# Two-layer graph attention: score tiles and value products of the first layer issued tile by tile instead of chunk by chunk

**Profiler page.** One profiled execution on the slowest core, in us unless ns is written; L12 is line 12 of the kernel. 1 busy time (PEld: TensorE's weight loads), 2 busy tenths in 40 slices (PEclk: granted clock), 3 DMA queues, 4 the chain that ended last, 5 costly groups with the idle time before them and its releaser, 6 DMA issues. The chain is left out here.

```text
span 4924.0 us, 64232 instructions
## 1 busy us (share of the span) xinstructions
PE 4662.0 (95%) x21736; PEld 1617.7 (33%) x21736; DVE 3920.4 (80%) x5066; ACT 2330.8 (47%) x3170; POOL 1458.6 (30%) x709
## 2 busy tenths in 40 slices
PE   6999999999999999999999996899999999999998
PEld 3334234234234234234234233232323232232322
DVE  7777877877877877877877876779788888879798
ACT  6675675575575575575575573222212122222220
POOL 2454454454454454454454462000000000000000
PEclk9999999999999999999999998999999999999999
DMA  7101201201201201201101202211112020202110
GB/s 260 26 1 43 60 1 44 60 1 44 60 1 44 59 2 44 57 4 44 55 6 26 56 5 71 69 36 51 53 35 70 26 70 18 70 18 70 35 44 18
DMA packets 178160, 216.46 MB, mean 44 GB/s; under 512 B 9488, under 2 KB 147088, under 8 KB 171664
## 3 DMA queue, kind: packets, MB, share of 16 engines
q1 hardware_dynamic: 177808, 211.92, 14.1%
HBM read 123.54 MB, written 38.01 MB: 33 GB/s over the span
## 5 line engine op out<-in xcount | busy, mean ns | idle before, releaser
L284 POOL TENSOR_TENSOR a_both<-a_e 128x1024 f32<-128x1024 f32 x512 | 1217.6, 2378 | 1536.8 <-ACT a_e L348 983.0
L348 ACT ACTIVATE a_e<-a_e 128x1024 f32<-128x1024 f32 x1024 | 1081.3, 1057 | 948.3 <-DVE a_e L466 909.6
L1167 DVE SCALAR_TENSOR_TENSOR b_p<-b_r,b_q,b_mask 128x1024 f32<-128x1024 f32 x1024 | 1248.3, 1278 | 122.0 <-PE b_den L1352 119.7
L466 DVE SCALAR_TENSOR_TENSOR a_e<-a_sc,a_limit 128x1024 f32<-128x1024 f32 x1024 | 1202.4, 1215 | 158.2 <-PE a_sc L684 143.0
L1346 PE MATMUL b_num<-b_p,b_u 128*64 128x512 f32 x4096 | 1010.3, 615 | 73.9 <-DVE b_p L1167 68.0
L694 PE MATMUL a_num<-a_e,a_v 128*64 128x512 f32 x4096 | 991.8, 605 | 8.1 <-DVE a_part L474 8.1
L683 PE MATMUL a_sc<-a_q_st,a_kh_st 128*128 128x512 f16 x2048 | 779.1, 380 | 46.4 <-DVE a_e L466 39.1
L684 PE MATMUL a_sc<-a_q_st,a_kl_st 128*128 128x512 f16 x2048 | 776.2, 379 | 0.0
L704 PE MATMUL a_den<-a_both,a_ones 128*64 128x512 f32 x2048 | 530.3, 596 | 34.0 <-POOL a_both L284 34.0
L1352 PE MATMUL b_den<-b_p,b_g 128*32 128x512 f32 x4096 | 549.8, 609 | 0.0
L1346 PEld LDWEIGHTS b_num<-b_p,b_u 128*64 128x64 f32 x4096 | 251.4, 137 | 691.2 <-issue 482.6
(11 more groups left out here) (123 smaller groups left out, 3290.1 us busy)
## 6 DMA issues: line engine op xcount, KB each, us to landing
b_r<-s_rows SPq DMA_DIRECT2D x32, 1024.0 KB, 6.4
a_kh_st<-a_k_hi SPq DMA_DIRECT2D x128, 128.0 KB, 2.3
a_kl_st<-a_k_lo SPq DMA_DIRECT2D x128, 128.0 KB, 2.4
a_xr<-x SPq DMA_DIRECT2D x8, 2048.0 KB, 14.5
b_xr<-x SPq DMA_DIRECT2D x32, 512.0 KB, 4.0
out<-b_xr SPq DMA_DIRECT2D x32, 512.0 KB, 3.2
a_h<-x SPq DMA_DIRECT2D x7, 2048.0 KB, 8.8
x<-a_o SPq DMA_DIRECT2D x7, 2048.0 KB, 8.5
```

Source lines behind the costliest of these rows:

```text
L284: nc.gpsimd.tensor_tensor(both[:], e[:, s, :, :], e[:, s + 1, :, :], ALU.add).then_inc(both_ready, 1)
L348: nc.scalar.activation(slot, slot, ACT.Exp, scale=float(D) ** -0.5).then_inc(p_ready, 1)
L466: nc.vector.scalar_tensor_tensor(e[:, jt % (2 * JC), :, :], sc[:, 2 * (jt % 2):2 * (jt % 2) + 2, :], -EDGE, spread(limit[:, jt % NT, ib * ...
L1167: last = nc.vector.scalar_tensor_tensor(p[:, jt % PB, k, :], r[:, hd, cols], q[:, hd, jt:jt + 1], mask[:, jt, cols], ALU.max, ALU.mult)
```

**Old kernel.**

| measure | value |
|---|---|
| median of 3 runs | 4926.8 us (4924.17 to 4927.03) |
| profiled execution, own time | 4925.86 us |
| its span | 4924.0 us |
| TensorE busy | 4662.0 us, 95% |
| VectorE busy | 3920.4 us, 80% |
| ScalarE busy | 2330.8 us, 47% |
| GpSimd busy | 1458.6 us, 30% |
| granted TensorE clock | 0.988 mean |

**Task.**

```python
h = jnp.maximum(_layernorm(x, axis=-1), 0.0)
# layer 0, on h, B = 8, N = 2048, H = 4, Dh = 64, CHUNK = 256
q, k, v = ...                                  # projections of h
scores = jnp.einsum('bhnd,bhjcd->bhnjc', q, kc) / jnp.sqrt(Dh)
scores = jnp.clip(scores, -10.0, 10.0)
scores = jnp.where(mask == 0, -10.0, scores)
attn = jax.nn.softmax(scores, axis=-1)         # over the 256 keys of one chunk
ctx = jnp.einsum('bhnjc,bhjcd->bhnd', attn, vc)
out = layernorm(ctx @ Wo.T + bo + x) * gamma + beta
x = x + out
# layer 1, with the same adjacency, follows
```

**Modification.**

`scores` and `apply` take the tiles they work on. The step loop calls both for tile 0 and then both for tile 1. The order on TensorE in one step was scores 0, scores 1, values 0, values 1, sum; it is now scores 0, values 0, scores 1, values 1, sum. Nothing else is touched: the products, the tiles, the buffers and the programs of the other engines are the same. The waits for the stacked keys and queries and for `normed` stay with tile 0; two others are met again on the second call of `scores`, already fulfilled.

```diff
-            def scores(b, pr, c):
+            def scores(b, pr, c, tiles):
...
-                if c == 0:
+                if c == 0 and 0 in tiles:
                     pe.wait_ge(k_begun, n * S_K)
                     pe.wait_ge(q_begun, n * S_Q)
...
-                for i in range(JC):
+                for i in tiles:
...
-            def apply(ch, pr, c):
-
-                pe.wait_ge(normed, ch + 1)
-                for i in range(JC):
+            def apply(ch, pr, c, tiles):
+
+                if 0 in tiles:
+                    pe.wait_ge(normed, ch + 1)
+                for i in tiles:
...
-                    if c + 1 < C_PR:
-                        scores(b, pr, c + 1)
-                    elif pr == 0:
-                        scores(b, 1, 0)
-                    elif nxt:
-                        scores(b + 1, 0, 0)
-                    apply(c0 + c, pr, c)
+                    for i in range(JC):
+                        if c + 1 < C_PR:
+                            scores(b, pr, c + 1, (i,))
+                        elif pr == 0:
+                            scores(b, 1, 0, (i,))
+                        elif nxt:
+                            scores(b + 1, 0, 0, (i,))
+                        apply(c0 + c, pr, c, (i,))
                     total(c0 + c, c)
                     behind(b, pr, ib, k, first, nxt)
...
-            scores(0, 0, 0)
+            scores(0, 0, 0, range(JC))
```

**Forecast.** The prediction took TensorE to bound the first layer: about 102 us of added switches, partly hidden, left about 64 us on top of the kernel before, giving 4990 us with a range of 4955 to 5030 us.

**Effect.** The kernel now needs 2.4% more time.

The changed kernel took 5042.09 us (median of 4 runs, 5040.19 to 5047.97), the kernel before 4925.49 us (4 runs, 4923.75 to 4927.03). The ratio is 1.0239, 95% interval 1.0221 to 1.0257, or 116.6 us more. The forecast was 4990 us with a range of 4955 to 5030: the right direction, and too small. The profiled execution of the changed kernel is the slowest of its four, 5047.97 us with a span of 5046.1.

What follows compares the result with a forecast made beforehand.

Steps and rivals of the forecast that it cites:

- TensorE bounds the layer: First layer, 140 to 2970 us: matmuls busy for 2744.80 of 2830.00 us, about 85 us idle; VectorE has 2215.38 us of work.
- only switches are added: Each of 512 first-layer steps: no work removed, two more switches between float16 scores and float32 value products.
- The waits that interleaving could shorten: First layer: small waits, 38.6 us for clipping the scores and 33.1 us for the sum on GpSimd.
- a switch between float16 and float32: Between scores and value products on TensorE: each change of type was said to cost about 0.10 us.
- strongest case for a faster kernel: Tile 0's value products fill the waits, early weight loads cover the switch: about 4870 us; faster by over 0.2%: 0.10.
- the price of the round trip: Each first-layer step: two added switches cost 0.20 us, or about 102 us over 512 steps.
- what is hidden: First layer: part of the 102 us falls into TensorE's idle time or the wait for GpSimd, leaving about 64 us.
- three in eight of all: Estimated share of steps where VectorE, also carrying layer norm work, sets the pace and the extra switches fall into TensorE's idle time.
- the sum's wait: End of a first-layer step: the later start of the sum swallows part of the 33.1 us waited for GpSimd.
- The prediction's 50 us: First layer, 1200 to 1250 us: VectorE busy for 45.84 of 50 us, TensorE for 44.13, so VectorE sets the pace.

**Why the direction was right and the size too small.**

**The main cause.** The change made the kernel 116.6 us slower (5042.09 against 4925.49 us) because each of the 512 steps of the first layer got one more round trip between score products that fill 128 columns of TensorE and value products that fill 64. In steps that wait for nothing the round trip costs 0.258 us (4.817 against 4.559 us a step). With the value products whole again and the sum put between the two score tiles, the clean step was the same 4.816 us and the kernel took 5051.89 us. With score products of 64 columns and the value bank released early, so that nothing changes width in such a step and hardly anything waits, the interleaved step took 4.325 us against 4.301 in chunk order. It is the width and not the type: in the kernel before, a float32 product of 128 columns that follows a float32 product of 64 starts 0.53 us after it, 0.10 over its stream of 0.43, and a float16 product that follows a float32 one at 128 columns starts after 0.43 us.

**Right: TensorE bounds the layer, and only switches are added.** The number of products is unchanged at 21736, TensorE is busy for 115.1 us more, and the layer grew by about 120 us in the profiled runs. The waits that interleaving could shorten were small. It did shorten two (the sum for GpSimd from 34.0 to 1.5 us, the scores for VectorE from 39.1 to 21.7), and the value products' new wait of 65.6 us for VectorE, up from 8.1, took that back.

**Right that the switch costs, with the wrong name for it.** The prediction called it a switch between float16 and float32. Its 0.10 us for each change is what the changed kernel shows, but it belongs to the change from 128 to 64 columns and back, as the 0.53 and 0.43 us just given show; between scores and values the two come together. Its strongest case for a faster kernel, 4870 us, was a switch covered by early weight loads. The trace shows the opposite: a weight load starts a product ahead while the width stays, and only with its own product where the width changes.

**Mis-sized: the price of the round trip.** The prediction read 0.20 us a step from the starts: 0.10 for each change. The changes cost that. But cutting the block of value products in two also adds 0.05 us, the time that a first pair takes over its stream of 0.86 us even when the sum follows at the same width (0.91). Before, that was paid once a step, inside the 1.77 us that two tiles took; now it is paid twice. The term is 512 x 0.258 = 132 us and not 102. All of it could be read ahead of time: two tiles took 1.77 us, which is 0.05 more than twice 0.86.

**Wrong: what is hidden.** The prediction let 38 of 102 us vanish in steps where VectorE sets the pace (three in eight of all) and in the sum's wait. In the net it was 15 of 132 us by the medians (132 less 116.6), and 13 in the profiled execution, the slowest of its four. A graph goes through eight stages of eight steps, one for each pair of heads and block of 512 queries. By stage, in the profiled runs, those 13 us are two terms:

- Where eight steps grew by less than eight round trips, about 29 us were hidden in all. Nearly all of it is the centring stage of VectorE (a step grew by 0.109 us, 8.5 us in all) and the projection stage of the first pair (it shrank by 0.053 us, 17.6 us in all), whose step of 6.749 us had been 0.35 longer than the one with the same products in the second pair (6.400). The context stage, in which VectorE also carries layer norm work, hid almost nothing (+0.245 us): TensorE's records fill its whole length there.
- Where they grew by more, about 16 us came on top, and the prediction had no term for it. The value products of tile 0 now start 0.96 us into a step and not 1.82, and meet VectorE's normalising of the chunk that still holds their PSUM bank. At the start of the statistics stage, in which VectorE takes the layer norm's statistics of the next graph, this wait is 1.29 us, after one of 0.55 us for the clipping. In five graphs of the profiled run the granted clock then fell to 1.2 GHz for 3.41 us, which cost 1.6 us each, 8.0 in all. Without such a drop the stage grew by 0.308 us a step, little more than the bare round trip.

The prediction's 50 us with VectorE busy for 45.84 lay mostly in the centring stage and stood for stages that carry other work. In the statistics stage VectorE was as busy (36.46 of 37.86 us), TensorE nearly so (35.60), and nothing was hidden.

**The wait for the bank is the smaller part.** VectorE frees the bank by multiplying the value products with the inverted sum, and it does so behind adding the chunk before to the context. With these two swapped the wait of the value products fell from 64.9 to 37.9 us and the clock drops from five to one, and the changed kernel stayed at 5045.37 us. The same swap made the kernel before 13 us slower, 4940.85 us, so that with it interleaving costs 104.5 us and not 116.6. The wait still counts once the gaps go: with 64-column scores and VectorE's order as it was, interleaving still cost 39.1 us (4926.99 against 4887.88), and releasing the bank earlier brought the interleaved kernel to 4912.47 us. Of the 24.6 us that remain, about half stand in the projection stage of the first pair (6.948 against 6.748 us a step, or 12.8 us over its 64 steps), where the swap alone had cost 0.277 us a step at full width.

**What stays open.** With 64-column scores one half of the columns is free, and a value product starts there 0.01 us after a score product, so that cut also lets halves overlap. The clean step in chunk order, 4.301 us, is still what the streams alone add up to (eight scores of 0.215 and three pairs of 0.86, 4.30 us), so the overlap won nothing beyond the gaps; whether it hides some of the 0.05 us of a first pair is not shown. Nor is it shown what TensorE does in the 0.10 us: the late weight load and the lost time stand at the same place, and no run parts them. Why the clock fell in five graphs and not in the sixth of the middle ones, with the same waits ahead of it, is open too.

**What to carry to other kernels.**

Count the changes of array width on TensorE before interleaving two kinds of matmul: here each round trip between 128- and 64-column products cost 0.26 us, and finer interleaving paid it 512 times to save waits of some 70 us. A change of width already stood elsewhere in the kernel before, at the projections, and could have shown that the width costs and the type does not. Read such prices from start to start, for a group that stands alone as well as for a block. Count a cost as hidden only up to what a stage has to spare: what its step takes over a step with the same TensorE work that waits for nothing. Here that was 1.38 us in the centring stage (5.937 against 4.559), 0.35 in the projections of the first pair (6.749 against 6.400) and 0.17 in the statistics (4.733 against 4.559), and busy shares did not tell it. Then look which buffer wait the earlier work runs into. Look at the granted clock of a stage before giving its growth to a wait.

**What was not expected of the hardware.**

- A change of width costs although the records show TensorE busy. The 0.10 us lies within the modelled end of the matmul before (0.38 us on record, 0.22 us to the next start in a row). The same hides short waits: with 64-column scores in interleaved order, 0.17 us a step of waiting for VectorE stood only in the row of the weight load.
- Weight loads run a product ahead only while the width stays. At a change the load starts with its own product (both at 211.91 for the values, both at 212.92 for the scores).
- A wait of 1.29 us of TensorE, 0.55 us of waiting shortly before it, was followed by 3.41 us at a granted clock of 0.5 in five of six graphs. The mean clock of the whole layer still rounds to 1.00.
- Alternating float16 and float32 products cost nothing visible at equal width: with 64-column scores 0.22 us from the last score product to the values, as between two score products, and at 128 columns 0.43 us from the last projection product to the scores, the length of its stream.
- In the kernel before, normalising ahead of the addition on VectorE moved the whole kernel by 13 us (4940.85 against 4927.69) although it changed no amount of work; the loss is in the projection steps of the first pair, 7.026 us instead of 6.749.
